# The last slots of a pipelined middle stage and its seam to a recurrence: another PSUM bank, a second buffer, filler products, statistics in two parts

### What does this kernel compute?

```python
# layer 0
x = x + recurrent_net(_ln_c(x))          # 1024 tokens an image, h = tanh(xg + h @ w_hh.T), h has 512
t = _to_tokens(x)
t = t + top2_of_8_experts(_ln_t(t))
# layer 1
x = x + conv_rows(_ln_c(x))              # row by row: out = relu(conv1d(x_row + out_before, 9 taps) + bias)
t = _to_tokens(x)
Wx = einsum(_ln_t(t), W)                 # then over ALL tokens:
Wx = (Wx - mean(Wx)) * rsqrt(var(Wx) + eps) * gamma + beta
t = t + scan(y -> sigmoid(Wx_t + y @ V.T))   # 1024 steps, y is 32 x 128
```

### What was edited?

In slots without `put`, the tokens of `ln` go to a bank that the experts no longer use, and the taps no longer wait for VectorE. `LC` has two halves. In the odd ones of these slots, four filler products stand ahead of the token transposes and four ahead of the taps. The first 126 of 128 pieces of the statistics are combined in slot 267, and the last two are merged in at the seam, in seven small operations. The zero fill, the opening of the accumulation banks and a first sigmoid move ahead of the scaled weight. Twenty filler products stand around the weight's transpose. The first eight input products of the last stage become one of 512 columns. (The waits of SyncE on `spilled`, now two semaphores, are left out below.)

```diff
-        LC = sb("LC", [128, TOK])
+        LC = sb("LC", [128, 2, TOK])
+        def tokens_at(s, on):
+            if "put" in on:
+                return bC[:, 256 + 128 * (1 - s):384 + 128 * (1 - s)]
+            return bank[2][:, 0:128]
@@ gpsimd, slot
+                if isinstance(i, int) and i == GROUPS + LAG["wx"] - 3:
+                    pool.wait_ge(pre_ready, STEPS * GROUPS)
+                    nc.gpsimd.memset(INP[:, :, :, :], 0.0).then_inc(zero_ready, 1)
@@ gpsimd, after the slots
-            nc.gpsimd.memset(INP[:, :, :, :], 0.0).then_inc(zero_ready, 1)
@@ scalar
-                        act.wait_ge(spilled, 16 * l)
-                    nc.scalar.copy(LC[:, :], bM[:, 0:TOK]).then_inc(lc_sb, 1)
+                        act.wait_ge(spilled[s], 16 * (l >> 1))
+                    nc.scalar.copy(LC[:, s, :], bM[:, 0:TOK]).then_inc(lc_sb, 1)
             run(slot)(act)
+            nc.scalar.activation(DN[:, :], EX[:, :], ACT.Sigmoid)
             act.wait_ge(fwst_sb, 1)
@@ vector, slot
+                if isinstance(i, int) and i == GROUPS + LAG["wx"] - 3:
+                    nc.vector.bn_aggr(MV4[:, :], WXS[:, 0:GROUPS // 2 - 2, :].rearrange("p t s -> p (t s)"))
                 if "ln" in on:
-                    tok = bC[:, 256 + 128 * (1 - s):384 + 128 * (1 - s)]
+                    tok = tokens_at(s, on)
@@ vector, after the slots
             dve.wait_ge(wxs, GROUPS // 2)
-            nc.vector.bn_aggr(MV4[:, :], WXS[:, :, :].rearrange("p t s -> p (t s)")).then_inc(mv4_ready, 1)
+            part = 2 / (GROUPS // 2)
+            link(nc.vector.bn_aggr(MV5[:, :], WXS[:, GROUPS // 2 - 2:, :].rearrange("p t s -> p (t s)")))
+            nc.vector.tensor_scalar(MV5[:, 1:2], MV5[:, 1:2], part, None, ALU.mult)
+            link(nc.vector.tensor_tensor(MVD[:, :], MV5[:, 0:1], MV4[:, 0:1], ALU.subtract))
...
+            nc.vector.tensor_tensor(MV4[:, 1:2], MV4[:, 1:2], MVQ[:, :], ALU.add).then_inc(mv4_ready, 1)
@@ tensor
+            def keep_warm(count):
+                for _ in range(count):
+                    mm(bank[3][:, :], EWH[:, 0:128], EWL[:, 0:512], start=True, stop=True)
                 step(0)
+                late = "ln" in on and "put" not in on
+                if late and s == 1:
+                    keep_warm(4)
                 if "ln" in on:
                     pe.wait_ge(t3c_ready, (l >> 1) + 1)
-                    pe.wait_ge(y_ready, q >> 1 if "conv" in on else GROUPS // 2)
-                    tok = bC[:, 256 + 128 * (1 - s):384 + 128 * (1 - s)]
+                    if late:
+                        pe.wait_ge(comb_done, GROUPS)
+                    else:
+                        pe.wait_ge(y_ready, q >> 1)
+                    tok = tokens_at(s, on)
...
-                if "conv" in on and "ln" in on:
+                if "conv" in on and "ln" in on and not late:
                     pe.wait_ge(l_tok, l + 1)
+                if late and s == 1:
+                    keep_warm(4)
                 if "conv" in on and second:
                     taps(split, 3 * TAPS).then_inc(conv_ps, 1)
@@ tensor, after the slots
+            pe.wait_ge(zero_ready, 1)
+            for h in range(2):
+                zeros(512, bank[h]).then_inc(banks_open, 1)
+            keep_warm(16)
             pe.wait_ge(fws_ready, 1)
             nc.tensor.transpose(bank[7][:, 0:C], FWS, IDN).then_inc(fwst_ps, 1)
+            keep_warm(4)
             pe.wait_ge(fwst_sb, 1)
...
-            pe.wait_ge(zero_ready, 1)
-            for h in range(2):
-                zeros(512, bank[h]).then_inc(banks_open, 1)
-            for piece in range(PIECES):
-                inputs(0, 0, piece)
+            pe.wait_ge(lr_ld, 16)
+            pe.wait_ge(shift_ready, 1)
+            mm(bank[0][:, :].rearrange("p (w b) -> p w b", b=B), FWST[:, :],
+               XR[:, 0:1, :].rearrange("p a (b w) -> p (a b) w", b=B)[:, :, 0:HALF].rearrange("p b w -> p w b"),
+               start=False, stop=True, skip_group_check=True).then_inc(wx2_ps, PIECES)
```

More of the change, by code:

```diff
@@ L111, in metaformer @@
         T3C = sb("T3C", [128, 2 * TOK])
-        LC = sb("LC", [128, TOK])
+        LC = sb("LC", [128, 2, TOK])
+        MV5, MVD, MVQ = sb("MV5", [128, 2]), sb("MVD", [128, 1]), sb("MVQ", [128, 1])
         CCH, CCL = (sb(n, [128, 2 * IMGS, WW + 2 * PAD], F32R) for n in ("CCH", "CCL"))
@@ L165, in metaformer @@
          r2_ready, xlt_ready, t23_ps, xl_sb, cc_ready, conv_ps, y_ready, t3c_ready, t4_ps, mv3_ready, r3_ready,
-         l_tok, t5_ps, lc_sb, wx_ps, wxs, spilled, xr_ld) = (sem(n) for n in (
+         l_tok, t5_ps, lc_sb, wx_ps, wxs, xr_ld) = (sem(n) for n in (
              "xin_ready", "z_ps", "th_ready", "inp_ready", "pre_ready", "tanh_done", "h_sb", "o_ps", "tc_ready", "t1_ps",
@@ L170, in metaformer @@
              "conv_ps", "y_ready", "t3c_ready", "t4_ps", "mv3_ready", "r3_ready", "l_tok", "t5_ps", "lc_sb",
-             "wx_ps", "wxs", "spilled", "xr_ld"))
+             "wx_ps", "wxs", "xr_ld"))
+        spilled = [sem(f"spilled{half}") for half in range(2)]
         (mv4_ready, r4_ready, fws_ready, fwst_ps, fwst_sb, lr_ld, wx2_ps, pre2, y2, added, stored) = (
@@ L275, in row @@
                 for u in range(PER_ROW):
+                    half = (u + LAG["ln"]) % 2
                     wait_first(sp, lc_sb, PER_ROW * r + u + 1, sp_waits)
                     sp.dma_start(lt_rows[bass.ds(some_row(r), 1), :, u * TOK:(u + 1) * TOK].rearrange("r c n -> (r c) n"),
-                                 LC[:, :]).then_inc(spilled, 16)
+                                 LC[:, half, :]).then_inc(spilled[half], 16)
                     if u == 6 and between:
@@ L305, in _ @@
             row(HH - 1)
-            wait_first(sp, spilled, 16 * GROUPS, sp_waits)
+            for half in range(2):
+                wait_first(sp, spilled[half], 8 * GROUPS, sp_waits)
             def four_rows(q, loads):
@@ L732, in _ @@
             dve.wait_ge(wxs, GROUPS // 2)
-            nc.vector.bn_aggr(MV4[:, :], WXS[:, :, :].rearrange("p t s -> p (t s)")).then_inc(mv4_ready, 1)
+            part = 2 / (GROUPS // 2)
+            link(nc.vector.bn_aggr(MV5[:, :], WXS[:, GROUPS // 2 - 2:, :].rearrange("p t s -> p (t s)")))
+            nc.vector.tensor_scalar(MV5[:, 1:2], MV5[:, 1:2], part, None, ALU.mult)
+            link(nc.vector.tensor_tensor(MVD[:, :], MV5[:, 0:1], MV4[:, 0:1], ALU.subtract))
+            nc.vector.scalar_tensor_tensor(MV4[:, 0:1], MVD[:, :], part, MV4[:, 0:1], ALU.mult, ALU.add)
+            nc.vector.scalar_tensor_tensor(MVQ[:, :], MVD[:, :], part * (1 - part), MVD[:, :], ALU.mult, ALU.mult)
+            link(nc.vector.scalar_tensor_tensor(MV4[:, 1:2], MV4[:, 1:2], 1 - part, MV5[:, 1:2], ALU.mult, ALU.add))
+            nc.vector.tensor_tensor(MV4[:, 1:2], MV4[:, 1:2], MVQ[:, :], ALU.add).then_inc(mv4_ready, 1)
             dve.wait_ge(r4_ready, 1)
@@ L839, in slot @@
                 step(0)
+                late = "ln" in on and "put" not in on
+                if late and s == 1:
+                    keep_warm(4)
                 if "ln" in on:
                     pe.wait_ge(t3c_ready, (l >> 1) + 1)
-                    pe.wait_ge(y_ready, q >> 1 if "conv" in on else GROUPS // 2)
-                    tok = bC[:, 256 + 128 * (1 - s):384 + 128 * (1 - s)]
+                    if late:
[3 more added lines that the diff above has]
+                    tok = tokens_at(s, on)
                     half = TOK * ((s + LAG["ln"]) % 2)
                     for m in groups:
-                        last = mm(tok[m, :], T3C[:, half + m.start:half + m.stop], IDN, start=("conv" not in on),
+                        last = mm(tok[m, :], T3C[:, half + m.start:half + m.stop], IDN, start=late,
                                   stop=True, skip_group_check=True)
@@ L873, in slot @@
                     for m in groups:
-                        last = mm(bZ[m, 256 + half:256 + half + TOK], FWT[:, m], LC[:, :], start=True, stop=True,
+                        last = mm(bZ[m, 256 + half:256 + half + TOK], FWT[:, m], LC[:, 1 - s, :], start=True, stop=True,
                                   skip_group_check=True)
@@ L940, in _, with zeros @@
             run(slot)(pe)
+            def zeros(cols, to=bank[6]):
+                return mm(to[:, 0:cols], ZERO[:, 0:128], ZERO[:, 0:cols], start=True, stop=True)
+            pe.wait_ge(zero_ready, 1)
+            for h in range(2):
+                zeros(512, bank[h]).then_inc(banks_open, 1)
+            keep_warm(16)
             pe.wait_ge(fws_ready, 1)
             nc.tensor.transpose(bank[7][:, 0:C], FWS, IDN).then_inc(fwst_ps, 1)
+            keep_warm(4)
             pe.wait_ge(fwst_sb, 1)
@@ L957, in inputs @@
                    src, start=False, stop=True, skip_group_check=True).then_inc(wx2_ps, 1)
-            def zeros(cols, to=bank[6]):
-                return mm(to[:, 0:cols], ZERO[:, 0:128], ZERO[:, 0:cols], start=True, stop=True)
-            pe.wait_ge(zero_ready, 1)
-            for h in range(2):
```

(5 more changed lines are left out.)

### Where does the old version spend its time?

One profiled execution on the slowest core, in us unless ns is written; L12 is line 12 of the kernel. 1 busy time (PEld: TensorE's weight loads), 2 busy tenths in 40 slices (PEclk: granted clock), 3 DMA queues, 4 the chain that ended last, 5 costly groups with the idle time before them and its releaser, 6 DMA issues.

```text
span 3992.6 us, 206335 instructions
## 1 busy us (share of the span) xinstructions
PE 3821.2 (96%) x79002; PEld 3249.1 (81%) x79002; DVE 2475.3 (62%) x10709; ACT 1440.4 (36%) x5316; POOL 1350.7 (34%) x3105
## 2 busy tenths in 40 slices
PE   5789999999999999999999999999999869999998
PEld 4578889898989898988888888888888656666665
DVE  7777777777777777777777777777777611111111
ACT  7533333333333333333333333333333212222222
POOL 5324444444444444444444444444444310000000
PEclk8899999999999999999999999999999869999999
DMA  4200000000000000000000000000000001111111
GB/s 156 58 7 12 11 11 11 11 11 11 11 11 11 11 11 11 16 11 11 11 11 11 11 11 11 11 11 11 11 11 11 19 11 47 42 47 42 42 47 53
DMA packets 218883, 87.99 MB, mean 22 GB/s; under 512 B 139952, under 2 KB 205904, under 8 KB 218704
## 3 DMA queue, kind: packets, MB, share of 16 engines
q1 hardware_dynamic: 215168, 83.91, 8.1%
q10 hardware_dynamic: 3664, 3.37, 0.3%
HBM read 53.70 MB, written 33.55 MB: 22 GB/s over the span
## 4 chain that ended last, share of the span: by engine, by line
PE 64%; DVE 17%; issue 10%; POOL 4%; DVEq 2%; ACT 0%; ACTq 0%; POOLq 0%; DMA 0%; SPq 0%
PE bank L829 16%; PE bank L960 7%; PE bank L973 7%; PE bank L817 7%; DVE ACC L652 6%; PE bank L911 6%; PE bank L858 6%; PE bank L904 5%; PE bank L956 4%; POOL R L430 2%; PE bank L882 1%; PE bank L846 1%; PE bank L891 1%; DVE INP L669 1%; DVE H L622 1%
## 5 line engine op out<-in xcount | busy, mean ns | idle before, releaser
L829 PE MATMUL bank<-WHH,H 128*32 128x128 f32 x32768 | 1096.1, 274 | 41.3 <-DVE H L622 41.1
L829 PEld LDWEIGHTS bank<-WHH,H 128*32 128x32 f32 x32768 | 859.4, 110 | 140.0 <-DVE H L622 95.4
L817 PE MATMUL bank<-WIH,INP 128*32 128x128 f32 x16384 | 635.9, 273 | 1.5 <-DVE INP L669 1.5
L973 PEld LDWEIGHTS bank<-Y,VT 128*128 128x128 f32 x2048 | 318.4, 192 | 249.3 <-ACT Y L539 249.3
L652 DVE SCALAR_TENSOR_TENSOR ACC<-bank,GR,ACC 128x128 f32<-128x128 f32 x1792 | 513.8, 334 | 0.8 <-ACT ACC L494 0.3
L817 PEld LDWEIGHTS bank<-WIH,INP 128*32 128x32 f32 x16384 | 469.0, 110 | 2.1 <-DVE INP L669 2.0
L960 PE MATMUL bank<-INP 128*128 128x384 bf16 (+1 forms) x1546 | 462.9, 356 | 0.5 <-DVE ACC L740 0.5
L744 DVE TENSOR_SCALAR bank<-INP,SH 128x512 f32<-128x512 f32 x66 | 49.6, 754 | 625.4 <-ACT Y L539 624.2
L973 PE MATMUL bank<-Y,VT 128*128 128x32 f32 x2048 | 413.2, 284 | 0.9 <-ACT Y L539 0.9
L539 ACT ACTIVATE Y<-bank 128x32 f32<-128x32 f32 x1024 | 201.8, 197 | 524.6 <-PE bank L973 524.6
L511 ACT ACTIVATE EX<-MX 128x1 f32<-128x1 f32 x256 | 75.6, 295 | 825.3 <-DVE MX L701 825.3
(11 more groups left out here) (143 smaller groups left out, 7281.3 us busy)
## 6 DMA issues: line engine op xcount, KB each, us to landing
CI<-in_x SPq DMA_DIRECT2D x64, 256.0 KB, 2.6
XR<-in_x SPq DMA_DIRECT2D x32, 512.0 KB, 4.6
lt_rows<-LC SPq DMA_DIRECT2D x256, 64.0 KB, 1.6
XR<-lt_rows SPq DMA_DIRECT2D x32, 512.0 KB, 3.3
out<-X SPq DMA_DIRECT2D x8, 2048.0 KB, 8.7
WHH<-in_w_hhT ACTq DMA_DIRECT2D x1, 1024.0 KB
X<-in_conv_w ACTq DMA_DIRECT2D x1, 576.0 KB
WIH<-in_w_ihT ACTq DMA_DIRECT2D x1, 512.0 KB
```

What stands on the lines that cost most here:

```text
L817: mm(pre[B * j:B * j + B, 0:128].rearrange("p (k i) -> p k i", k=KH), INP[:, par, k, t * B:(t + 1) * B], of_group(WIH[:, k, :], j), start= ...
L829: last = mm(bPRE[t % 2][B * j:B * j + B, 0:128].rearrange("p (k i) -> p k i", k=KH), H[:, ph, k, pt, :], of_group(WHH[:, k, :], j), start= ...
L973: mm(bank[w // 16][:, (w % 16) * B:(w % 16 + 1) * B], VT[:, :], YS[:, (w - 1) % WW, :], start=False, stop=True, skip_group_check=True).the ...
```

### How fast was the old version?

| what | us |
|---|---|
| median of 3 runs | 3988.31 (3987.9 to 3989.45) |
| the profiled execution | 3994.38, its span 3992.6 |
| PE busy / DVE busy / ACT busy / POOL busy | 3821.2 / 2475.3 / 1440.4 / 1350.7 |
| middle stage in full operation (window 200 to 2900) | PE busy 2663.8 of 2700, granted clock 1.00 |
| tail, window 3210 to 3220 | PE busy 6.10 of 10, granted clock 0.67 |
| tail: start of one relu of the convolution to the next | 3201.23 to 3216.85 |
| seam, window 3240 to 3250 | PE busy 2.16 of 10, granted clock 0.50 |
| last stage, window 3300 to 3600 | ACT 429 instructions, granted clock 1.00 |

### What was predicted before the run?

Full middle slots were taken as bound by TensorE, the tail as one chain through four engines, mostly at the lower clock. Tail 17, seam 2, last stage 5 and some tenths made 24 to 25 us off 3988.3: 3963, range 3948 to 3977.

### Faster or slower?

The kernel now needs 0.75% less time.

The changed kernel takes 3961.82 us (median of 4 runs, 3960.2 to 3964.32) against 3988.88 us (3987.9 to 3990.57) for the kernel before on the same chip: 27.06 us less, a ratio of 0.9925, with a 95% interval of 0.9913 to 0.9937.

A forecast was written before the change was run, and what follows sets the result against it.

The forecast's parts named there:

- The full slots of the middle stage: Middle stage: slots bound by TensorE at full clock, products left alone by the change, so no effect expected.
- The feared loss of 0.1 us in each full slot: Middle stage, strongest way to slower: LC halves or moved waits cost 0.1 us in each of 256 slots, 26 us.
- The tail gives about 17 us: Four pairs of tail slots: 22 us less if fillers keep the clock up, 8 to 12 if not; 17 taken.
- The waits: Tail, per pair: 1.4 us go before the first taps and 1.5 us before the second, 2.9 in all.
- The upper clock: Tail, per pair: with fillers keeping the clock up, the taps' 6.07 us would be about 3.6.
- The second `LC` buffer: A second buffer for LC was forecast to be worth some tenths of a us, once.
- The seam gives 2 us: Seam: combining falls from 3.63 to about 2 us, earlier shift and sigmoid give 1.5, fillers may cost that; 2 taken.
- A warm start of the last stage: Last stage: its first 35 us at the lower clock would speed up, about 11 us less, chance 0.45.
- The 5 us for the last stage: Last stage: the amount entered in the sum, from about 11 us at a chance of 0.45.
- the terms at their best: Whole kernel: everything working together was forecast to end near 3948 us.

### Why was the prediction right, and where a step was not?

The main cause of the outcome is that the taps of the tail no longer wait until VectorE has read tokens out of their PSUM bank. Added alone to the kernel before, that took 14.3 us off (3991.44 to 3977.14 us; by the interval of the ratio 9 to 19 us), about half of the 27.06 us of the whole change. With the bank alone taken back out of the changed kernel, 12.5 us of the gain were left (3979.22 us against 3991.69 for the kernel before on that chip). The tail of that kernel took 58.69 us from its first to its fifth relu, where the changed kernel takes 41.86 and the kernel before 60.29.

The Trainium skill, page "PSUM — Partial Sum Buffer", section "PSUM bank collisions raise a hardware error", says to guard PSUM by bank and quadrant and not by address, and its summary says to read one bank while the products go to another. The trace shows what this guard costs where the bank is shared: the tokens and the taps used different columns of one bank, and the wait between them was what the tail's length hung on. What unguarded access would do was not tried here.

Point by point, what the prediction said and what was measured:

- The full slots of the middle stage stay as they are. Right: the first relu of the tail comes at 3171.47 us before and 3170.22 after, and TensorE is busy 990.2 and 990.1 us of the window from 2000 to 3000. The feared loss of 0.1 us in each full slot did not come.
- The tail gives about 17 us. Right in size, with 18.4 us in the traces. The split was off. The waits were put at 2.9 us a pair, 11.6 in all; the bank alone gave 13.9 us in the traces (60.29 to 46.44), of which 1.3 are faster second taps (9.38 to 8.13 us over four pairs). The upper clock was put at 2.5 us a pair with fillers, 10 in all; the tail's fillers gave 3.3 us over four pairs (45.09 us in the change without any filler, 41.75 with those of the tail). One reason is the pair that was read, the longest of the four: its 13 second taps took 2.74 us, but in two of the four pairs they took 1.95 already. Another is that the second four fillers stand on the chain, behind the rounded input of the convolution. They take 1.20 us where all taps but the first would have waited some 0.9 us for the last of their input anyway. The third is that without fillers the second taps of the tail were at or near the upper clock already (1.88 to 2.08 us for 13), and that with them the clock still fell once: in the second pair four fillers took 1.72 us and 14 taps 2.67, where other pairs have 1.20 and 1.78.
- The second `LC` buffer is worth some tenths, once. Right in the one place where the kernel before shows it, at the last copy to `LC`:

```profile
3236.83 3.44 DMA lt_rows<-LC
3240.37 0.28 ACT LC L527
```

  The product that this copy reads had ended at 3239.83, so the transfer cost 0.5 us. With the own bank and one buffer no such wait stands on the chain, and three of the four pairs are within 0.3 us of those with two.
- The seam gives 2 us. This term was too small: it gave 4.8 us. In the change without any filler it gives 6.9 (15.13 to 8.22). On the chain, combining went from 3.63 us to 1.0 of small operations, the two products that open the banks (1.05 us) left it, the first input products went from 3.65 us to 2.04, and the sigmoid's table load of 1.28 us left the chain. These sum to 6.6. The Trainium skill, page "ScalarE: Activation LUTs", section "What ACT_TABLE_LOAD costs", gives about 1283 ns for such a load, and the trace agrees with 1.28 us. The twenty fillers take 2.1 us of that back: the scaled weight was there at 3224.92 us, and its transpose came behind them at 3227.53.
- A warm start of the last stage would give 11 us and has a chance of 0.45. The reason given for it is the step that failed. The prediction had the clock hang on the fillers and on how sparse the last slots are. The runs show that the new seam is enough by itself. With it and no filler at all, the last stage took 717.3 us from its first to its last sigmoid, and 717.2 us even with the old sparse tail, against 726.1 in the kernel before and 725.5 with its old seam behind a short tail. On the old seam the fillers did matter: with them alone it took 718.1 us. Each of these is one trace. The saving was 9.9 us in the traces. By the medians it must be smaller, as the change without bank and fillers brought 10.5 us, of which 6.9 are the seam's own length; some 4 us are left for the clock. The lower clock was also read as lasting 35 us before; from the first sigmoid it lasts 31.0 (3255.50 to 3286.47).
- Combining most of the statistics early costs nothing. The prediction had no term for it. In the changed kernel 3.47 us of it stand on the chain in slot 267. Its real cost is less, as part of that time would have been a wait: VectorE comes to the next tokens 3.07 us after the fifth relu (3212.08 to 3215.15), and in the kernel with the bank alone 1.94 us after it (3216.48 to 3218.42). So it costs 1.1 us there. From the fifth relu to the last `LC` copy the changed kernel takes 8.79 us, and the one with the bank alone 8.10.

So the total of 3963 us stands 1.2 us from the measured 3961.82 partly because errors cancelled: the clock under the fillers was put too high, and the wait of the taps and the seam's length too low. The 5 us for the last stage are a chance times 11 us, so that they lie near the 4 us of the medians is luck. The lower end of the range has a slip in it: the terms at their best, 22, 3.1, 11 and some tenths, make about 37 us and so 3952, not 3948.

Open: which part of the new seam brings the clock up (the single product, the table load gone from between the first steps, or the shorter seam as a whole) was not separated. Nor is it known how often the long stretch at the lower clock occurs in executions of the kernel before that were not traced. Its times spread over 11 us, with their mean granted clock: the two shortest of 29 executions had 0.984 (3987.34 and 3988.05 us), the longest 0.980 (3998.48 us), and the median clock was 0.982. The traced one had 0.979, below all of them. That points to less of the stretch in a usual execution, but this mean also takes in the first stage, whose clock differs from trace to trace (0.93 to 1.00 in its first 50 us).

### What carries over to other kernels?

When a pipeline drains, its slots stop being bound by the engine that bound them, and waits that cost nothing in full slots become the chain. So look at the tail by itself, and first at buffers and banks that the finished stages have left free: here one such bank gave 14 us for a few lines. Filler products can help where TensorE's own work is on the chain, and where they stand on the chain themselves they cost their own length; try each place of them alone. Here, beside the rest of the change, the tail's gave 3.3 us in the traces and the seam's cost 2.1, while on the kernel before all of them together gave 5.6 us by the medians (3991.69 to 3986.10), most of it behind the tail. A reduction moved earlier on an in-order engine has moved off the chain only if the next thing which that engine must do for the chain comes later than its end.

### What did the runs show of the hardware?

- TensorE at 10.00 us busy of 10 kept a granted clock of 0.50 for 29 us in the last stage of the kernel before with the bank alone, and for 31 us in the kernel before, though the same steps with the same filler products run at 1.00 afterwards. Full busy time in a trace was thus no guarantee of the upper clock. With the new seam and no filler the same steps came to 1.00 within 4 us. The Trainium skill, page "TensorE: Matmul & The Clock Gate", sections "What's actually happening" and "HAM oscillation — how this bites in real kernels", has the array run at 1.2 or 2.4 GHz by how busy it has been, and says that waits between short pieces of work bring it down again and again. The tail shows that with 0.59 to 0.71 in its windows from 3190 to 3230 before. In the section "Seeing it yourself" it warns that on trn2 the gate's recorded events can be unreliable, and that it has been seen stuck at a quarter for over 50 us. The stretch here was of 29 us and at a half, and no artefact of the record, as the steps themselves are 1.04 us apart instead of 0.70.
- A VectorE aggregate over 126 statistics (756 elements a partition) took 3.56 us, and one over two statistics (12 elements) 0.21 us.
